# Queries and keys first, values last, an earlier inverse, closing products spread over slots, norms on ScalarE

## The diff under test

- Queries' and keys' projections run in slots 0 and 1, the values' in slots 6 and 7; their buffers share space with others. Pair products move from slot 5 to slot 4, and the steps of the inverse from slot 7 and the tail to slots 5 and 6, with its way through DRAM asked for earlier.
- The rms statistics and `hn` of the next group are made in the tail instead of in slot 0.
- The merges are cut in halves with expert products between them. The second norm, the W2 product and the transposition back of group r-2 move from the tail and slot 0 to slots 0 to 3.
- Both layer norms' scaling goes from VectorE to ScalarE (one activation with scale and bias per tile).
- The choice of the best 4 experts by counting becomes `max`, `match_replace` and a subtraction. The gates are loaded with one DMA a step, not two. GpSimd makes one mask product fewer.
- The first chunk step of a round waits for the inverse and for `pt` later, at its second and third part.

```diff
                 if g + 1 < groups:
                     load_next(g)
-                if p >= 1:
-                    store(p - 1)
                 for i in range(NSTEPS):
                     if i == 4 and g < groups:
                         store_gate(g)
                         if g == 0:
                             for at_ in range(DEPTH):
                                 load_gate(0, at_)
-                    if i == 10 and g < groups:
+                    if i == 8 and g < groups:
                         relayout(g)
-                    if i == 16 and g < groups:
+                    if i == 9 and p >= 1:
+                        store(p - 1)
+                    if i == 11 and g < groups:
+                        load_again(g)
+                    if i == 13 and g < groups:
                         relayout_back(g)
                     load_behind(r, i)
...
+            def normalise(g):
+                act.wait_ge(rstd1_ready.sem, rstd1_ready.at(g, 1))
+                for t in range(TILES):
+                    ins = act.activation(xn_[g % 3][:, t, :], xin[:, t, :], ACT.Identity, scale=rstd[:, t:t + 1],
+                                         bias=less[:, 1, t:t + 1])
+                ins.then_inc(xn_ready.sem, 1)
...
+            def early(p, g, c):
+                if c == 0 and g is not None:
+                    project(g, 0)
                 if c == 1:
-                    small_exps(g, link)
-                    project(g, 0)
+                    if g is not None:
+                        project(g, 1)
+                    if p:
+                        turned(p - 1)
                 if c == 2:
-                    project(g, 1)
-                    for hf in range(2):
-                        act.wait_ge(*full_of(g, "brow", hf))
-                        act.activation(brow[:, 16 * hf:16 * hf + 16, :], chunks(bank(g, "brow", hf)), ACT.Copy) \
-                            .then_inc(emptied(g, "brow", hf), 1)
-                if c == 3:
-                    exp_of(g, "decay", decay)
-                    exp_of(g, "fromstart", fromst)
+                    if g is not None:
+                        for hf in range(2):
+                            act.wait_ge(*full_of(g, "brow", hf))
+                            act.activation(brow[:, 16 * hf:16 * hf + 16, :], chunks(bank(g, "brow", hf)), ACT.Copy) \
+                                .then_inc(emptied(g, "brow", hf), 1)
+                    if p:
+                        gelu2(p - 1)
+                if c == 3 and g is not None:
                     act.wait_ge(*full_of(g, "gateT"))
                     if g:
                         act.wait_ge(gate_stored.sem, gate_stored.at(g - 1, 16))
                     act.activation(gateT[:], bank(g, "gateT")[:, 0:P], ACT.Copy).then_inc(emptied(g, "gateT"), 1)
-                    for b2 in range(2):
-                        silu(g, b2)
-                        squares(g, b2)
-                if c == 4:
-                    project(g, 2)
-                    norms(g)
-                    project(g, 3)
-                if c == 5:
-                    silu(g, 2)
-                    silu(g, 3)
-            def norms(g):
+                    exp_of(g, "decay", decay)
+                    norms(g, 0)
+                if c >= 6 and g is not None:
+                    project(g, c - 4)
+            def late(p, g, after, c, link):
+                if c == 0:
+                    if g is not None:
+                        small_exps(g, link)
+                    if p:
+                        norm2(p - 1)
+                if c in (1, 2) and g is not None:
+                    silu(g, c - 1)
+                    squares(g, c - 1)
+                if c == 3 and g is not None:
+                    norms(g, 1)
+                if c == 5 and after is not None:
+                    normalise(after)
+                if c == 6 and after is not None:
+                    normalise_again(after)
...
             def norm2(p):
-                for hf in range(2):
-                    act.wait_ge(*full_of(p, "h2T", hf))
+                act.wait_ge(rstd2_ready.sem, rstd2_ready.at(p, 1))
+                for t in range(TILES):
+                    ins = act.activation(h2[:, t, :], x2[:, t, :], ACT.Identity, scale=rstd2[:, t:t + 1],
+                                         bias=less2[:, 1, t:t + 1])
+                ins.then_inc(h2_ready.sem, 1)
...
+                    if p is not None:
+                        delta_copy(p, c)
+                    if c == 4 and g is not None:
+                        exp_of(g, "fromstart", fromst)
                     if c:
                         gelu(r, 2 * c - 1)
-                    if c == 0 and p:
-                        gelu2(p - 1)
-                    if p is not None:
-                        delta_copy(p, c)
                     gelu(r, 2 * c)
-                    if g is not None:
-                        slot(g, c, link)
-                    if c == 0 and p:
-                        act.wait_ge(*full_of(p - 1, "final", 1))
-                        act.wait_ge(xx2_ready.sem, xx2_ready.at(p - 1, 1))
+                    early(p, g, c)
                     if p is not None:
                         o_copy(p, c)
                         o_squares(p, c)
-                    if c == 7 and after is not None:
-                        normalise_again(after)
+                    late(p, g, after, c, link)
                 gelu(r, 15)
                 if after is not None:
                     features(after)
+                if g is not None:
+                    merge(g)
+                if after is not None:
+                    feature_squares(after)
                 gelu(r, 16)
                 gelu(r, 17)
+                if after is not None:
+                    rms(after)
                 if g is not None:
+                    silu(g, 2)
+                    silu(g, 3)
                     keep_pt(p, g)
-                    out_gates(g)
-                if after is not None:
-                    feature_squares(after)
-                if g is not None:
-                    merge(g)
+                    out_gates(p, g)
...
+                link(dve.memset(top8[:, :, TOPK:8], -1.0))
+                for t in range(TILES):
+                    last = dve.match_replace(rest[:, t, :], top8[:, t, :], er[:, t, :], 0.0)
+                link(last)
+                link(dve.tensor_tensor(gun[:], er[:], rest[:], ALU.subtract))
+                dve.tensor_tensor(gfull[:, :, :].rearrange("p e t -> p t e"), gun[:], bc_last(erec[:, :], E), ALU.mult) \
+                    .then_inc(gate_ready.sem, 1)
...
+            def early(p, g, after, c, link):
                 if c == 0:
-                    dve.memset(raw[:, :, :, 0:PAD], 0.0)
+                    if g:
+                        dve.wait_ge(pt_ready.sem, pt_ready.at(g - 1, 1))
+                    dve.memset(raw_q[:, :, 0:PAD], 0.0)
+                    dve.memset(raw_kv[:, :, 0:PAD], 0.0)
                     logits = bank(g, "router")[:, 0:TILES * E].rearrange("p (t e) -> p t e", e=E)
                     dve.wait_ge(*full_of(g, "router"))
@@ -960,17 +995,12 @@
                     dve.tensor_tensor(lsh[:], logits, bc_last(lmax[:, :], E), ALU.subtract) \
                         .then_inc(emptied(g, "router"), 1)
-                    dve.wait_ge(rms_ready.sem, rms_ready.at(g, 1))
-                    dve.wait_ge(*copied(g, "xsT", 1))
-                    dve.tensor_tensor(hn[:], hT[:], rl[:, 0, :], ALU.mult).then_inc(hn_ready.sem, 1)
-                if c == 1:
                     dve.wait_ge(*full_of(g, "ab"))
                     dve.tensor_tensor(zab[:], bank(g, "ab")[:, 0:TILES * 2 * H].rearrange("p (t n) -> p t n", n=2 * H),
                                       bc_mid(rowb[:, 0:2 * H], TILES), ALU.add).then_inc(emptied(g, "ab"), 1)
+                if c == 1:
+                    decay_and_beta(g, link)
                 if c == 2:
-                    convolve(g, 0, link)
                     for hf in range(2):
                         dve.wait_ge(*full_of(g, "grow", hf))
@@ -980,19 +1010,48 @@
                     dve.wait_ge(*copied(g, "grow", 1))
                     dve.tensor_tensor(mcum, gcol, bc_mid(cst[:, C_UPTO:C_UPTO + C], NCH), ALU.mult) \
                         .then_inc(mcum_ready.sem, 1)
+                if c == 3 and after is not None:
+                    statistics(after)
+                if c == 4:
+                    scale_one(g, 1)
+                    pairs(g)
+                if c == 5:
+                    keys_in_columns(g)
+                if c == 6:
+                    invert(g, range(6, 10), link)
+                if c == 7:
+                    convolve(g, 2, link)
+            def late(p, g, c, link):
+                if c == 0:
+                    convolve(g, 0, link)
+                if c == 1:
+                    convolve(g, 1, link)
+                if c == 2:
```

(179 more changed lines are left out.)

318 lines of the change are left out of this document (150 added, 168 removed).

## The program it belongs to

```python
def step(S, inp):                      # per token; 4 heads, key width 32, value width 64
    q_t, k_t, v_t, g_t, b_t = inp
    S = S * jnp.exp(g_t)[..., None, None]
    kv = jnp.einsum('bhk,bhkv->bhv', k_t, S)
    delta = (v_t - kv) * b_t[..., None]
    S = S + k_t[..., :, None] * delta[..., None, :]
    return (S, jnp.einsum('bhk,bhkv->bhv', q_t, S))

def attn(x):
    h = rmsnorm(layernorm(x))
    q, k, v = (silu(causal_conv4(h @ W)) for W in (Wq, Wk, Wv))
    q, k = l2norm(q) * Kd ** (-0.5), l2norm(k)
    g, beta = -exp(A_log) * softplus(h @ Wa + dt_bias), sigmoid(h @ Wb)
    o = rmsnorm(scan(step, q, k, v, g, beta)) * silu(h @ Wg)
    x = x + o @ Wo
    return gelu(layernorm(x) @ W2 + b2) + x

def ffn(x):                            # 2 shared experts, 16 routed ones, the best 4 used
    gate = top4(softmax(x @ router_w.T))
    act = gelu(x @ routed_up) * gate
    return gelu(x @ shared_up) @ shared_down + act @ routed_down

xn = layernorm(x)
out = x + attn(xn) + ffn(xn)
```

## The kernel as it stood

| | before |
|---|---|
| time, median of 3 runs | 1210.42 us (1203.04 to 1211.34) |
| profiled execution: time | 1204.18 us |
| its span | 1202.4 us |
| PE busy | 921.9 us (77%) |
| VectorE (DVE) busy | 792.3 us (66%) |
| ScalarE (ACT) busy | 593.4 us (49%) |
| GpSimd (POOL) busy | 319.7 us (27%) |
| chain that ended last, by engine | PE 40%, DVE 30%, issue 14%, ACT 13% |
| mean granted TensorE clock | 0.877 of full speed |

### Profiler output for the unedited kernel

How to read it: one execution, slowest core, us unless ns; L and a number is a source line. 1 busy time by engine, 2 the same in 40 slices (tenths; PEclk the granted TensorE clock), 3 DMA queues, 4 the chain that set the end, 5 groups by cost and what they waited for, 6 DMA issues and landing times.

```text
span 1202.4 us, 42848 instructions
## 1 busy us (share of the span) xinstructions
PE 921.9 (77%) x19112; PEld 658.7 (55%) x19408; DVE 792.3 (66%) x1883; ACT 593.4 (49%) x967; POOL 319.7 (27%) x356
## 2 busy tenths in 40 slices
PE   2765597868979598785987779786887959887874
PEld 1444464656646465564746556475655647465663
DVE  2676277873887547884678847786488846787453
ACT  3564357345664257542674445753565526743220
POOL 1030026220253104430152302621045211422132
PEclk9778699978998699896998879997898969997896
DMA  4025011341114311142212401133111422132100
GB/s 124 6 60 133 19 37 39 84 96 38 25 42 90 81 46 41 40 98 51 55 40 64 107 26 40 41 88 90 42 42 38 92 45 55 39 81 65 52 8 17
DMA packets 166087, 68.36 MB, mean 57 GB/s; under 512 B 71952, under 2 KB 163344, under 8 KB 165904
## 3 DMA queue, kind: packets, MB, share of 16 engines
q1 hardware_dynamic: 165904, 65.62, 22.7%
HBM read 52.49 MB, written 13.11 MB: 55 GB/s over the span
## 4 chain that ended last, share of the span: by engine, by line
PE 40%; DVE 30%; issue 14%; ACT 13%; DMA 1%; POOL 1%; SPq 0%; POOLq 0%; DVEq 0%; ACTq 0%
PE ps L1263 16%; PE ps L1244 13%; DVE conv L872 9%; PE ps L1388 5%; PE ps L1451 3%; PE ps L1250 2%; DVE hid L1073 2%; DVE conv L1029 1%; ACT xin L640 1%; ACT sq L690 1%; PE ps L1296 1%; ACT conv L686 1%; ACT hid L756 1%; DVE xn L933 1%; DVE og L1107 1%
## 5 line engine op out<-in xcount | busy, mean ns | idle before, releaser
L513 POOL TENSOR_TENSOR omr<-oms,small 128x4 f32<-128x4 f32 x64 | 33.9, 529 | 547.6 <-DVE oms L1097 547.6
L1388 PEld LDWEIGHTS ps<-wdown,hid 128*128 128x128 f32 x1152 | 147.4, 194 | 41.7 <-issue 35.2
L872 DVE SCALAR_TENSOR_TENSOR conv<-raw,vecs,conv 128x1024 f32<-128x1024 f32 x96 | 152.9, 1592 | 23.9 <-ACT conv L624 21.6
L1244 PE MATMUL ps<-xnT,wup 128*128 128x512 f32 x288 | 162.7, 649 | 2.5 <-DVE og L1140 2.2
L1388 PE MATMUL ps<-wdown,hid 128*128 128x128 f32 x1152 | 158.9, 283 | 0.5 <-DVE hid L1073 0.5
L767 ACT ACTIVATE delta<-ps 128x256 f32<-128x256 f32 x64 | 24.6, 384 | 209.3 <-PE ps L1263 209.3
L1256 PEld LDWEIGHTS <-ident_b 128*128 128x128 bf16 x296 | 30.2, 102 | 171.8 <-issue 65.0
L543 POOL TENSOR_TENSOR og<-og,ogate 128x128 f32<-128x128 f32 x128 | 66.3, 539 | 170.4 <-DVE og L1107 170.4
L1073 DVE TENSOR_TENSOR hid<-hid,gates 128x512 f32<-128x512 f32 x128 | 92.5, 723 | 19.3 <-ACT hid L756 15.5
L756 ACT ACTIVATE hid<-ps 128x512 f32<-128x512 f32 x144 | 85.5, 594 | 37.0 <-PE ps L1244 36.0
L1244 PE MATMUL ps<-hn,wproj 128*128 128x512 f32 x192 | 94.0, 613 | 3.3 <-ACT rl L728 2.3
(11 more groups left out here) (155 smaller groups left out, 1966.9 us busy)
## 6 DMA issues: line engine op xcount, KB each, us to landing
gates<-scratch_gate_dram SPq DMA_DIRECT2D x256, 128.0 KB, 4.8
xin<-in_x_dram SPq DMA_DIRECT2D x8, 512.0 KB, 7.5
xres<-in_x_dram SPq DMA_DIRECT2D x8, 512.0 KB, 6.7
scratch_a_dram<-xin SPq DMA_DIRECT2D x8, 512.0 KB, 2.6
rl<-scratch_a_dram SPq DMA_DIRECT2D x32, 128.0 KB, 3.5
scratch_t_dram<-raw SPq DMA_DIRECT2D x8, 512.0 KB, 2.6
rl<-scratch_t_dram SPq DMA_DIRECT2D x32, 128.0 KB, 3.6
out_dram<-og SPq DMA_DIRECT2D x8, 512.0 KB, 3.3
```

Source lines behind the costliest of these rows:

```text
L513: link(pool.tensor_tensor(tmp, src, k_(eps).broadcast_to(list(src.shape)), ALU.add))
L872: ins = dve.scalar_tensor_tensor(out=cv, in0=raw[:, b4, :, i:i + T], scalar=w, in1=cv, op0=ALU.mult, op1=ALU.add)
L1244: pe.matmul(bank(g, *job), lhs, rhs, start=True, stop=True).then_inc(filled(g, *job), 1)
L1388: ins = pe.matmul(ps[:, BANK_Y, t * P:(t + 1) * P], h[:, t * P:(t + 1) * P], wdown[:, m, :], start=(m == 0 and t == 0), stop=(m == BLKS - ...
```

## Timing with the edit

The edit cost 4.1% of the run time.

The changed kernel takes 1259.0 us (median of 4 runs, 1256.24 to 1260.38) against 1210.88 us for the kernel before, run beside it. The ratio is 1.0408, with a 95% interval of 1.036 to 1.0457: slower by 4%.

The account below looks back on a forecast made before the run. The prediction held that no single engine bounds the kernel and the loss lies mostly in the tail. Terms of 9 + 2 + 1 - 3 = 9 us a round, 72 us over 8 rounds, gave 1210 - 72 = 1138 us, range 1085 to 1200 us.

Parts of the forecast that it names:

- The gain: Tail, around the inverse's merges: starting the inverse a slot and a half sooner removes about 9 of 10.42 us of TensorE idling.
- the term of 9 us: Tail of each round: about 9 us of TensorE's idle time around the inverse's merges removed by the earlier start.
- The other terms: Per round: 2 us saved by scalings moved to ScalarE, about 1 us by a higher tail clock, 3 us lost to slot waits.
- The price: Inside the slots: new waits of 3 us a round, as engine queues are in order and chunk steps stand behind the preparation.
- The strongest counter-case: Slots 4 to 7: VectorE's waits grow eight slots by 2 us each, round 4 us slower, about 1242 us; chance of slower 0.12.

## Looking back

### Why the prediction was wrong

The main cause of the slowdown is one line that the prediction never priced: the gates of an expert step, 256 KB broadcast to 128 partitions, were loaded by one transfer of 2 x 64 x 512 in place of two transfers of 64 partitions. While such loads run, 54 GB/s are moved at a DMA share of 0.15 of 16 engines, at least 4.9 us a load, and the two transfers that take the triangular inverse through DRAM wait behind them: they land after 9.0 and 13.4 us, where they took 2.6 us each in the kernel before. With only the order of the two outer dimensions altered, 64 x 2 x 512 (and the experts' weights laid out to match), the changed kernel takes 1151.07 us instead of 1259.0 us, a ratio of 0.9522 to the kernel before (0.9482 to 0.9563). With two transfers of 64 partitions it takes 1152.84 us.

- **The gain: the earlier inverse removes about 9 of the 10.42 us in which TensorE idles around the merges in the tail, and with the other terms the round gets 9 us shorter, so 1138 us.** Of the rest of the change this was about right in size. With the gate loads spread by the swapped dimensions, the round takes (1055.4 - 130.3) / 7 = 132.2 us against 139.9 us, 7.7 us less where 9 were forecast, and the kernel takes 1151.07 us. Its chain in mid-run has 1.5 us of such idle time around the merges in place of 10.42 us, so the term of 9 us is borne out. The other terms (2 us for the scalings moved to ScalarE, 1 us for the clock, 3 us of new waits) were not run one by one. Nor is all of the 7.7 us shown to come from the schedule: the gates are now read in pieces of 2 KB in place of 512 B, and no run has the old order with two loads of such pieces.
- **The price: 3 us for new waits inside the slots, with the inverse's way through DRAM lying under slot work.** This is the step that failed. The changed kernel's round came to 145.5 us, 13.3 us above the 132.2 us of the kernel with spread loads. The two stores of the inverse are of that size: 9.0 + 13.4 = 22.4 us against 4.9 + 3.4 = 8.3 us, 14.1 us a round. The inverse is started earlier so that its way through DRAM lies under other work, and this way is just what was made slow; for 4 us of the second store and the loads behind it (696 to 700 us) no compute engine works at all. The waits also show in the clock: the mean granted clock is 0.86 in the changed kernel and 0.906 with the loads spread, and TensorE is busy 944.0 us against 924.9 us for the same 19112 products.
- **The merged gate load stands in no term of the sum, neither as a gain nor as a cost.** The DMA packets did fall from 166,087 to 113,095 and the queue's share of 16 engines from 22.7% to 18.5%. Both look like relief; neither shows that the work sits on few engines. Put into the kernel before by itself, this edit makes it 1282.13 us, 6% slower (ratio 1.0601, 1.0542 to 1.066), so it costs time in the old order of the work too.
- **The strongest counter-case: VectorE's waits for the pair products and for DMAs hold the recurrence's next step, 2 us in each of eight slots, about 1242 us.** It named waits for DMAs in slots 5 to 7, which is the right place, but that its number came near 1259.0 us is luck: measured are not eight small waits but two transfers that are 6.4 and 10.8 us longer than before. At 0.12 its side was given too little, since the change touched a transfer that shares engines with the critical ones.
- **Rivals.** Byte offsets of the source tiles are out: with them at multiples of 64 bytes the kernel takes 1251.47 us, its ratio overlapping the changed kernel's. The load of the residual input just ahead is a small part: issued later, it gives 1242.86 us, about 16 us less. Number and size of the loads are out: two loads of 128 KB with an outer dimension of 2 give 1281.48 us, and one of 256 KB with 64 outside gives 1151.07 us.

No view lists the 16 engines, but three readings agree on two of them. The share of 0.15 is 2.4 engines, other traffic included. Of the 128 packets of each store, 16, two engines' part of an even split, come only after the gates' packets. And with 64 outside the same 128 loads have 1792 = 128 x 14 more packets of 4 B, as when 16 engines close a load and not 2. The Trainium skill's page "DMA: Bandwidth & Descriptors", section "Rules for kernel authors", says of such a shape: "an outermost dim of size c < 16 — e.g. a leading zero-stride broadcast of c copies — confines the whole DMA to at most c engines". This case's traces agree, by those three readings; and swapping the dimensions to 64 x 2 lets the load land after 3.4 us.

### What to carry to other kernels

When two DMAs are merged into one, look at the outermost dimension of the result first: the merged load with 2 outside cost 108 us that the same load with 64 outside did not. Judge a background load by what it does to the critical transfers issued behind it, by their time to landing before and after, and not by packets or mean DMA share, both of which improved here. And when a change of schedule loses, give it another look with its side edits undone one at a time: under this loss lay a gain of 4.8% (1151.07 us, ratio 0.9522).

### What the runs showed of the hardware beyond that

Two engines slowed each other. In the kernel before, two of the three steps of one of a round's four convolutions took 3.26 and 3.27 us on VectorE while GpSimd's mask products of 3.34 and 3.23 us ran beside them, against 1.28 us elsewhere (kernel before, a line's min, median and max in ns, and instructions in order of time):

```profile
L872 DVE SCALAR_TENSOR_TENSOR conv<-raw,vecs,conv x2: 3261/3264/3268, 625.3 to 628.6; 128x1024 f32<-128x1024 f32 x2
```

```profile
624.12 3.34 POOL L531 TENSOR_TENSOR raw<-decay,brow 128x1024 f32<-128x1024 f32 x1
...
627.54 3.23 POOL L532 TENSOR_TENSOR raw<-raw,cst 128x1024 f32<-128x1024 f32 x1
```

The change made one mask product fewer and moved the others away from the convolutions; the product of 3.34 us took 2.36 us there, and the mean convolution step fell from 1592 to 1282 ns. But in its place the product for `hn` rose from 1.23 to 2.43 us, since GpSimd's residual sum now runs at the same time (kernel after, instructions in order of time):

```profile
732.85 2.35 POOL L571 TENSOR_TENSOR xres<-raw,xres 128x1024 f32<-128x1024 f32 x1 [22.27 <-DVE raw L1173]
733.85 2.43 DVE L1054 TENSOR_TENSOR hn<-hT,rl 128x1024 f32<-128x1024 f32 x1 [1.13 <-PE ps L1289]
```

The Trainium skill's page "Advanced Engine Details and Errata", section "GPSIMD Details", states that GpSimd shares a read and a write interface with VectorE and conflicts with its instructions that have two SBUF inputs. The trace agrees: the slowed convolution steps and `hn` both have two such inputs, and `hn` took 1.2 us more, on the chain, just before the next round's first chunk step. The changed kernel's first two `hn` products, with no such GpSimd sum beside them, still took 1.23 us. What moving the sum would gain was not tried.

Broadcasts in pieces of 2 KB landed sooner than those in pieces of 512 B: a gate load of 128 KB to 64 partitions took 3.0 us against 4.8 us in the kernel before. The neighbouring work differs between the two, so the size of the piece alone is not shown to be the reason.
